# One load's wait, GpSimd's small operations and one low part moved in an eight-core language-model layer

## The chip, the cores and the metric

The kernel runs on all 8 cores of one Trainium2 chip, one sequence of 512 tokens on each, with no traffic between them. The time is that of the slowest core, in device microseconds (us). A profile shows the slowest core of one execution; its span is the time from the first to the last instruction.

## The reference

Eight sequences go through an embedding with a small convolution, one attention layer and one feed-forward layer with quantised weights and inputs. Cut to what matters here:

```python
x = emb_table[sequences] * sqrt(128) + positional_encoding      # 512 tokens x 128
x = transpose(x)                                                # 128 x 512
xc = conv(x, conv_w, 3 taps) + conv_b
y0 = concat([x,  einsum(softmax(x,  axis=1), spos0)])           # tiles 0 and 1 of h
y1 = concat([xc, einsum(softmax(xc, axis=1), spos1)])           # tiles 2 and 3 of h
h = concat([y0, y1], axis=1)                                    # 512 x 512
u = layernorm(h)
z = layernorm(u) * gamma + beta
q, k, v = z @ qkv                                               # each 512 x 512
h = h + u + softmax(causal(q @ k.T / sqrt(512))) @ v @ o_proj
h = h + quantised_feed_forward(layernorm(h))
```

## The kernel before

The rows of h are four tiles of 128 (T = 512, P = 128, NT = 4). The kernel multiplies weights first: qk = Wq Wk^T and vo = Wv Wo, each a sum over four chunks of 128 rows of the weights. For accuracy each float32 operand is split into a high part (`..._hi`) and a low part (`..._lo`, the operand less its high part), and a product is three matmul terms: high by high, high by low and low by high. Term 0, 1 and 2 of `vo_first(c, term)` are these for chunk c of vo; term 1 needs the low part of o and term 2 the low part of v. `vo_first` does output tiles 0 and 1 of vo, `vo_chunk(c)` tiles 2 and 3.

There is no scheduler: the order in which calls stand in each engine's program is the order in which that engine works, and engines wait for each other through semaphores (`wait_ge`) that other engines count up (`then_inc`). An engine stops at a wait; nothing behind it goes ahead.

- SyncE (SP) issues the loads. Wq and Wk of chunks 1 and 2, positions and small tables go first. Then SP waits for a gather and issues chunk 3 of Wq and Wk (`raw_qk`), four chunks of Wv and Wo (`raw_vo`, 512 KB each), gamma and beta, and later the feed-forward weights.
- GpSimd builds constants, issues the four gathers of the token embeddings (`gather`, line 322, semaphores `gathered[0]` to `gathered[3]`), then makes the low parts of Wv (`wv_lo_part`, line 329, counted by `wvo_lo_ready`), then `ln_constants`: for each group of tiles (0; 1 and 2; 3) two operations that give z's scale (lines 343 and 345) and five that give u's scale and bias (lines 346 to 353), each on 128x1 or 128x2 elements. The four `residual` operations (line 358) follow.
- VectorE adds positions to the gathered rows (line 988), makes low parts (line 942, all of them), the statistics of h (`h_statistics`, line 1014; `h_means`, line 1018, counted by `h_moments`) and z (`normalise`, line 1023).
- ScalarE makes the high parts of Wv and Wo together (`weight_hi`, line 435, counted by `wvo_hi_ready`), the exponentials of the two token softmaxes, and copies out of PSUM.
- TensorE does, around the change, `vo_first` (line 731), the second extension of the tokens (`tok_ext(1)`, line 639), `vo_chunk` (line 746), the transposes of z (`z_t`, line 758) and v (`v_tile`, line 769).

Of the kernel before, what the change touches and what calls it, by code (L numbers as in the profile page):

```python
# [41 lines left out]
LN_GROUPS = (slice(0, 1), slice(1, 3), slice(3, 4))  # L42
LN_STEPS = 7
LATE = (0, 1, 2, 3)
# [14 lines left out]
def program(nc, x_idx, emb, pos, conv_w, conv_b, spos, wqk, wvo, gamma, beta, ffn_w, ffn_b, out):  # L59
    with ExitStack() as ctx:  # L60
        def sb(name, shape, dt=F32):
            return ctx.enter_context(nc.sbuf_tensor(name, shape, dt))
# [53 lines left out]
        mv_h = sb("mv_h", [P, NT, 2])  # L116
        ln = sb("ln", [P, LN_STEPS, NT])
        z = sb("z", [P, NT, T])
# [23 lines left out]

        vz, scale_z, ve, r1, scale_u, mr, bias_u = (ln[:, i, :] for i in range(LN_STEPS))
        hsum, sqsum, fve, fr, amax, fxs, yguard, finv = (fsm[:, i, :] for i in range(8))
# [69 lines left out]
        h_moments = sem("h_moments")  # L214
        ln_step = sem("ln_step")
        z_ready = sem("z_ready")
# [52 lines left out]
        def _(sp):  # L269
# [12 lines left out]
            sp.dma_start(spos_f[:, :, :], spos).then_inc(conv_loaded, 16)  # L282
            sp.wait_ge(gathered[2], 16)
            pair(raw_qk, wqk, 3, qk_loaded)
# [18 lines left out]
        def _(pool):  # L303
# [27 lines left out]

            def ln_constants(g):

                rows = LN_GROUPS[g]
                n = g * LN_STEPS  # L340
                m, v = mv_h[:, rows, 0], mv_h[:, rows, 1]
                lone_wait(pool, h_moments, rows.stop)
                pool.tensor_scalar(vz[:, rows], v, 1.0 + EPS, EPS * EPS, ALU.mult, ALU.add).then_inc(ln_step, 1)
                pool.wait_ge(ln_step, n + 1)
                pool.tensor_tensor(scale_z[:, rows], vz[:, rows], minus_half[:, rows], ALU.pow).then_inc(ln_step, 1)
                pool.tensor_scalar(ve[:, rows], v, 1.0, EPS, ALU.mult, ALU.add).then_inc(ln_step, 1)
                pool.wait_ge(ln_step, n + 3)
                pool.tensor_tensor(r1[:, rows], ve[:, rows], minus_half[:, rows], ALU.pow).then_inc(ln_step, 1)
                pool.wait_ge(ln_step, n + 4)
                pool.tensor_scalar(scale_u[:, rows], r1[:, rows], 1.0, 1.0, ALU.mult, ALU.add).then_inc(ln_step, 1)  # L350
                pool.tensor_tensor(mr[:, rows], m, r1[:, rows], ALU.mult).then_inc(ln_step, 1)
                lone_wait(pool, ln_step, n + 6)
                pool.tensor_scalar(bias_u[:, rows], mr[:, rows], -1.0, 0.0, ALU.mult, ALU.add).then_inc(ln_step, 1)

# [50 lines left out]
            gather()  # L405
            for c in range(NT):
                wv_lo_part(c)
            ln_constants(0)
            ln_constants(1)
            ln_constants(2)  # L410
            pool.wait_ge(ln_step, len(LN_GROUPS) * LN_STEPS)
            for i in range(NT):
# [221 lines left out]
        def _(pe):  # L634
# [91 lines left out]
            def vo_first(c, term):  # L726

                pe.wait_ge(*((wvo_hi_ready, c + 1), (wo_lo_ready, c + 1), (wvo_lo_ready, c + 1))[term])
                l, r = ((wvo_hi, wvo_hi), (wvo_hi, wvo_lo), (wvo_lo, wvo_hi))[term]
                for j in range(2):  # L730
                    ins = pe.matmul(vo_bank[j][:, :], l[:, c, 0, cols(j)], r[:, c, 1, :],
                                    start=(c == 0 and term == 0), stop=(c == NT - 1 and term == 2))
                    if c == NT - 1 and term == 2:
                        ins.then_inc(vo_ps, 1)
# [158 lines left out]
            vo_first(3, 0)  # L893
            vo_first(2, 2)
            tok_ext(1)
            vo_first(3, 1)
            vo_first(3, 2)
# [42 lines left out]
        def _(dve):  # L940
# [416 lines left out]
```

## Time and profile before

| | |
|---|---|
| timed runs | 97.37, 92.0 and 91.19 us; median 92.0 |
| profiled execution | 91.01 us |
| its span, slowest core (core 0) | 89.2 us |
| spans of the eight cores | 86.7 to 89.2 us |
| busy: TensorE, VectorE, ScalarE, GpSimd | 79.7, 64.5, 43.0, 42.2 us |

The profiled execution's own time holds the span and what lies around it. A share of busy time is a mean over all stages; what a stage is bound by is read from its timeline. In the timelines quoted below, one row is a group of like instructions that follow each other: its start, how long it lasted, engine, line of the kernel, operation, output and inputs, how many, and in brackets how long the engine was idle before it and who ended that. Buffer numbers are left out of names, so `tr` stands for two PSUM banks and `acc` for four.

### The profile page before, as it was taken

Reading aid. Unit: us, or ns where it says so; the run is one execution under the profiler, and the core shown is the slowest. Engines: PE = TensorE matmul, PEld = TensorE weight load, DVE = VectorE, ACT = ScalarE, POOL = GpSimd, SP = SyncE. Lnnn points to the kernel's source line nnn. Section 1 sums busy time; section 2 is a strip of 40 time slices with the busy share of each in tenths; the row PEclk is TensorE's granted clock in tenths of the full one; section 3 lists DMA queues with packets and bytes.
Section 4 is the critical chain, followed back from the end, with each engine's and each line's share of the span. In section 5 each row is a group of like instructions: output and inputs, shape, how many; then the busy total and the mean of one; then the engine's idle time right before and its main releaser. Section 6 shows DMA issues by size and latency. Waiting matters only on the chain.

```text
span 89.2 us, 1327 instructions; the slowest of 8 cores (86.7 to 89.2 us)
## 1 busy us (share of the span) xinstructions
PE 79.7 (89%) x452; PEld 64.2 (72%) x452; DVE 64.5 (72%) x128; ACT 43.0 (48%) x95; POOL 42.2 (47%) x70
## 2 busy tenths in 40 slices
PE   5995599999999798999999999999999999998700
PEld 5973587768865485878799979889999767864400
DVE  0270879899667778998999299868657737889860
ACT  4240322974989609776082202341268548558200
POOL 5057800002535778889900520029983602677850
PEclk9999999999999999999999999999999999999995
DMA  1899935999999200000000000000000000030045
GB/s 22 285 155 178 323 125 101 220 309 242 279 233 278 110 0 4 0 0 7 7 0 0 0 0 0 0 0 7 0 0 0 0 0 0 0 118 0 0 159 194
DMA packets 4502, 7.49 MB, mean 84 GB/s; under 512 B 976, under 2 KB 2000, under 8 KB 4496
## 3 DMA queue, kind: packets, MB, share of 16 engines
q1 hardware_dynamic: 3936, 6.63, 27.5%
q10 hardware_dynamic: 432, 0.52, 1.6%
q0 software_dynamic: 128, 0.26, 0.9%
q8 instruction: 3, 0.05, 0.2%
q14 instruction: 3, 0.02, 0.1%
HBM read 6.36 MB, written 1.05 MB: 83 GB/s over the span
## 4 chain that ended last, share of the span: by engine, by line
PE 52%; DMA 18%; POOL 8%; issue 7%; ACT 6%; DVE 4%; SPq 1%; DVEq 0%; POOLq 0%
PE acc L639 13%; PE acc L769 13%; DMA raw_vo<-in_wvo 9%; PE tr L795 6%; DMA xs<-in_emb,idx 5%; DMA idx<-in_x_idx 4%; PE acc L866 3%; PE acc L746 3%; PE tok L795 3%; POOL wvo_lo L329 3%; PE acc L822 3%; PE acc L814 3%; PE acc L815 3%; ACT wvo_hi L435 2%; PE tok L758 2%
## 5 line engine op out<-in xcount | busy, mean ns | idle before, releaser
L329 POOL TENSOR_TENSOR wvo_lo<-raw_vo,wvo_hi 128x512 fp32r<-128x512 f32 x4 | 5.2, 1296 | 14.3 <-DVE wvo_lo L942 14.3
L435 ACT ACTIVATE wqk_hi<-acc 128x512 fp32r<-128x512 f32 x8 | 4.8, 598 | 12.9 <-PE acc L639 6.5
L639 PE MATMUL acc<-zt_hi,qk_hi 128*128 128x256 f32 x32 | 9.2, 286 | 0.0
L639 PE MATMUL acc<-zt_hi,qk_lo 128*128 128x256 f32 x32 | 9.0, 281 | 0.0
L639 PE MATMUL acc<-zt_lo,qk_hi 128*128 128x256 f32 x32 | 9.0, 281 | 0.0
L942 DVE TENSOR_TENSOR wqk_lo<-acc,wqk_hi 128x512 fp32r<-128x512 f32 x8 | 5.3, 679 | 3.7 <-ACT wqk_hi L435 3.7
L498 ACT ACTIVATE zt<-tok,bet,gam 128x128 f32<-128x128 f32 x16 | 6.0, 462 | 2.9 <-PE tok L758 2.9
L322 POOL DMA_INDIRECT xs<-in_emb,idx x4 | 4.9, 1216 | 4.1 <-DMA idx<-in_x_idx 3.2
L435 ACT ACTIVATE wqk_hi<-raw_qk 128x512 fp32r<-128x512 f32 x5 | 3.1, 630 | 6.7 <-DMA raw_qk<-in_wqk 6.7
L769 PE MATMUL acc<-vo_hi,zt_hi 128*128 128x512 f32 x16 | 6.4, 399 | 0.0
L715 PE MATMUL acc<-wqk_hi 128*128 128x512 f32 x16 | 4.6, 409 | 2.0 <-DVE wqk_hi L965 1.9
L769 PE MATMUL acc<-vo_hi,zt_lo 128*128 128x512 f32 x16 | 6.3, 397 | 0.0
L769 PE MATMUL acc<-vo_lo,zt_hi 128*128 128x512 f32 x16 | 6.3, 396 | 0.0
L369 POOL TENSOR_SCALAR raw_qk<-raw_qk 128x512 f32<-128x512 f32 x4 | 2.5, 619 | 7.8 <-DVE raw_qk L1198 7.8
L639 PEld LDWEIGHTS acc<-zt_lo,qk_hi 128*128 128x128 f32 x32 | 6.0, 189 | 0.0
L639 PEld LDWEIGHTS acc<-zt_hi,qk_hi 128*128 128x128 f32 x32 | 6.0, 189 | 0.0
L639 PEld LDWEIGHTS acc<-zt_hi,qk_lo 128*128 128x128 f32 x32 | 6.0, 189 | 0.0
L942 DVE TENSOR_TENSOR wqk_lo<-raw_qk,wqk_hi 128x512 fp32r<-128x512 f32 x8 | 5.3, 689 | 0.1
L389 POOL TENSOR_TENSOR raw_qk<-raw_qk,fb_bc 128x512 f32<-128x512 f32 x4 | 5.1, 1280 | 0.4 <-DVE raw_vo L1087 0.4
L435 ACT ACTIVATE wvo_hi<-raw_vo 128x1024 fp32r<-128x1024 f32 x4 | 4.3, 1065 | 1.7 <-DMA raw_vo<-in_wvo 1.7
L715 PEld LDWEIGHTS acc<-wqk_hi 128*128 128x128 f32 x16 | 2.8, 188 | 3.1 <-issue 2.3
L378 POOL TENSOR_SCALAR fsm<-fsm 128x1 f32<-128x1 f32 x4 | 1.0, 254 | 7.9 <-ACT h L534 7.6
(187 smaller groups left out, 241.0 us busy)
## 6 DMA issues: line engine op xcount, KB each, us to landing
raw_vo<-in_wvo SPq DMA_DIRECT2D x4, 512.0 KB, 8.6
raw_qk<-in_wqk SPq DMA_DIRECT2D x5, 256.0 KB, 4.5
raw_qk<-in_ffn_w SPq DMA_DIRECT2D x1, 1024.0 KB, 9.4
out<-raw_vo SPq DMA_DIRECT2D x3, 256.0 KB, 2.2
raw_qk<-in_wqk SPq DMA_DIRECT2D x1, 512.0 KB, 5.0
raw_qk<-in_wqk ACTq DMA_DIRECT2D x1, 256.0 KB, 3.6
pos_sb<-in_pos SPq DMA_DIRECT2D x1, 256.0 KB
fb_bc<-in_ffn_b SPq DMA_DIRECT2D x1, 256.0 KB, 9.6
```

The source lines that it names most:

```text
L322: pool.indirect_dma_start(xs[:, j, :], None, emb, bass.IndirectOffsetOnAxis(ap=idx[:, j:j + 1].bitcast(U32), axis=0)).then_inc(gathered[j] ...
L329: pool.tensor_tensor(wvo_lo[:, c, 0, :], raw_vo[:, c, 0, :], wvo_hi[:, c, 0, :].bitcast(F32), ALU.subtract).then_inc(wvo_lo_ready, 1)
L389: pool.tensor_tensor(h2b[:, i, :], h2[:, i, :], fb_bc[:, :], ALU.add).then_inc(h2b_ready, 1)
L435: return act.activation(dst, src, ACT.Copy, **kw)
L498: ins = act.activation(zt[:, i % 2, c, :], z_bank[i % 2][:, cols(c)], ACT.Identity, bias=bet[:, c:c + 1], scale=gam[:, c:c + 1])
L639: ins = pe.matmul(out_ap, l, r, start=(n == 0), stop=(n == len(terms) - 1))
L715: pe.matmul(acc[j][:, :], l[:, c, 0, cols(j)], r[:, c, 1, :], start=(c == 0 and n == 0), stop=False)
L746: ins = pe.matmul(vo_bank[j][:, :], l[:, c, 0, cols(j)], r[:, c, 1, :], start=(c == 0 and n == 0), stop=(c == NT - 1 and n == 2))
L769: ins = pe.matmul(acc[i % 2][:, :], l[:, c, cols(i)], r[:, c, :], start=(c == 0 and n == 0), stop=(c == NT - 1 and n == 2))
L795: pe.matmul(s_bank[i][:, 0:w], l[:, c, cols(i)], r[:, c, 0:w], start=(c == 0 and t == 0), stop=False)
L814: pe.matmul(o_bank[i][:, :], pt_hi[:, PT_AT[i] + k, :], v_hi[:, k, :], start=(k == 0), stop=False)
L942: return dve.tensor_tensor(dst, full, hi.bitcast(F32), ALU.subtract)
```

## The change

The wait ahead of chunk 3's load goes from gather 2 to gather 0. GpSimd's `ln_constants` is cut into `ln_for_z` (two operations) and `ln_for_u` (five), with a semaphore for each, and these stand between the low parts of Wv. The low part of Wv of chunk 2 moves from GpSimd to VectorE (`wv2_lo_part`), with its own semaphore. VectorE's statistics and means of tiles 1 and 2 move forward. On TensorE the second extension goes behind the second term of chunk 3. `ln_for_u` holds the same five instructions as before, with the same waits for each other.

```diff
+        V_LOW = ((wvo_lo_ready, 1), (wvo_lo_ready, 2), (wv2_lo_ready, 1), (wvo_lo_ready, 3))
...
-            sp.wait_ge(gathered[2], 16)
+            sp.wait_ge(gathered[0], 16)
             pair(raw_qk, wqk, 3, qk_loaded)
             for c in range(NT):
                 pair(raw_vo, wvo, c, vo_loaded)
...
-            def ln_constants(g):
+            def ln_for_z(g):
                 rows = LN_GROUPS[g]
+                lone_wait(pool, h_moments, rows.stop)
+                pool.tensor_scalar(vz[:, rows], mv_h[:, rows, 1], 1.0 + EPS, EPS * EPS, ALU.mult, ALU.add)\
+                    .then_inc(ln_z_step, 1)
+                pool.wait_ge(ln_z_step, g * Z_STEPS + 1)
+                pool.tensor_tensor(scale_z[:, rows], vz[:, rows], minus_half[:, rows], ALU.pow).then_inc(ln_z_step, 1)
+
+            def ln_for_u(g):
...
             constants()
             gather()
-            for c in range(NT):
-                wv_lo_part(c)
-            ln_constants(0)
-            ln_constants(1)
-            ln_constants(2)
-            pool.wait_ge(ln_step, len(LN_GROUPS) * LN_STEPS)
+            wv_lo_part(0)
+            ln_for_z(0)
+            wv_lo_part(1)
+            ln_for_z(1)
+            ln_for_u(0)
+            ln_for_u(1)
+            wv_lo_part(3)
+            ln_for_z(2)
+            ln_for_u(2)
+            pool.wait_ge(ln_u_step, len(LN_GROUPS) * U_STEPS)
...
-                pe.wait_ge(*((wvo_hi_ready, c + 1), (wo_lo_ready, c + 1), (wvo_lo_ready, c + 1))[term])
+                pe.wait_ge(*((wvo_hi_ready, c + 1), (wo_lo_ready, c + 1), V_LOW[c])[term])
...
             vo_first(2, 2)
+            vo_first(3, 1)
             tok_ext(1)
-            vo_first(3, 1)
             vo_first(3, 2)
             vo_chunk(0)
...
+            def wv2_lo_part():
+                sub(wvo_lo[:, 2, 0, :], raw_vo[:, 2, 0, :], wvo_hi[:, 2, 0, :]).then_inc(wv2_lo_ready, 1)
...
-                dve.wait_ge(ln_step, LN_STEPS * (0, 1, 1, 2)[i] + 2)
+                dve.wait_ge(ln_z_step, Z_STEPS * ((0, 1, 1, 2)[i] + 1))
...
             tok_softmax(1)
+            h_statistics(3, 1)
             wo_lo_part(2)
-            h_statistics(3, 1)
+            wv2_lo_part()
+            h_means(3, 1)
+            h_means(3, 2)
+            wo_lo_part(3)
             tok_sel_lo(1)
-            wo_lo_part(3)
             qk_lo_part(0)
             qk_lo_part(1)
-            h_means(3, 1)
-            h_means(3, 2)
             normalise(0)
```

On GpSimd, behind the gathers, stood four low parts of Wv (`wvo_lo<-raw_vo,wvo_hi`) and then all small operations (`ln`):

```order
L329 TENSOR_TENSOR wvo_lo<-raw_vo,wvo_hi 128x512 [waits wo_lo_ready] x4
L343 TENSOR_SCALAR ln<-mv_h 128x1 [waits h_moments]
L345 TENSOR_TENSOR ln<-ln,minus_half 128x1 [waits ln_step]
L346 TENSOR_SCALAR ln<-mv_h 128x1
L348 TENSOR_TENSOR ln<-ln,minus_half 128x1 [waits ln_step]
L350 TENSOR_SCALAR ln<-ln 128x1 [waits ln_step]
L351 TENSOR_TENSOR ln<-mv_h,ln 128x1
L353 TENSOR_SCALAR ln<-ln 128x1 [waits ln_step]
L343 TENSOR_SCALAR ln<-mv_h 128x2 [waits h_moments]
```

and now, in the same place:

```order
L335 TENSOR_TENSOR wvo_lo<-raw_vo,wvo_hi 128x512 [waits wo_lo_ready]
L342 TENSOR_SCALAR ln<-mv_h 128x1 [waits h_moments]
L345 TENSOR_TENSOR ln<-ln,minus_half 128x1 [waits ln_z_step]
L335 TENSOR_TENSOR wvo_lo<-raw_vo,wvo_hi 128x512 [waits wo_lo_ready]
L342 TENSOR_SCALAR ln<-mv_h 128x2 [waits h_moments]
L345 TENSOR_TENSOR ln<-ln,minus_half 128x2 [waits ln_z_step]
L352 TENSOR_SCALAR ln<-mv_h 128x1
L354 TENSOR_TENSOR ln<-ln,minus_half 128x1 [waits ln_u_step]
L356 TENSOR_SCALAR ln<-ln 128x1 [waits ln_u_step]
L357 TENSOR_TENSOR ln<-mv_h,ln 128x1
L359 TENSOR_SCALAR ln<-ln 128x1 [waits ln_u_step]
```

followed, with nothing between, by:

```order
L352 TENSOR_SCALAR ln<-mv_h 128x2
L354 TENSOR_TENSOR ln<-ln,minus_half 128x2 [waits ln_u_step]
L356 TENSOR_SCALAR ln<-ln 128x2 [waits ln_u_step]
L357 TENSOR_TENSOR ln<-mv_h,ln 128x2
L359 TENSOR_SCALAR ln<-ln 128x2 [waits ln_u_step]
L335 TENSOR_TENSOR wvo_lo<-raw_vo,wvo_hi 128x512 [waits wo_lo_ready]
L342 TENSOR_SCALAR ln<-mv_h 128x1 [waits h_moments]
L345 TENSOR_TENSOR ln<-ln,minus_half 128x1 [waits ln_z_step]
```

The fourth low part now stands behind z's and u's operations of the first two groups, and there are three low parts in all. On TensorE, the end of `vo_first` (writes `tr0` and `tr1`), with the second extension (writes `tok0`) and the start of `vo_chunk(0)` (`acc2`), before:

```order
L731 MATMUL tr0<-wvo_hi,wvo_lo 128x512 [waits wvo_lo_ready]
L731 MATMUL tr1<-wvo_hi,wvo_lo 128x512
L639 MATMUL tok0<-sel_hi,spos_hi 128x512 [waits tok_norm,sel_lo_ready]
L639 MATMUL tok0<-sel_lo,spos_hi 128x512
L639 MATMUL tok0<-sel_hi,spos_lo 128x512
L731 MATMUL tr0<-wvo_lo,wvo_hi 128x512 [waits wo_lo_ready]
L731 MATMUL tr1<-wvo_lo,wvo_hi 128x512
L731 MATMUL tr0<-wvo_hi,wvo_lo 128x512 [waits wvo_lo_ready]
L731 MATMUL tr1<-wvo_hi,wvo_lo 128x512
L746 MATMUL acc2<-wvo_hi 128x512 [waits qk_lo_ready]
```

and after:

```order
L741 MATMUL tr0<-wvo_hi,wvo_lo 128x512 [waits wv2_lo_ready]
L741 MATMUL tr1<-wvo_hi,wvo_lo 128x512
L741 MATMUL tr0<-wvo_lo,wvo_hi 128x512 [waits wo_lo_ready]
L741 MATMUL tr1<-wvo_lo,wvo_hi 128x512
L649 MATMUL tok0<-sel_hi,spos_hi 128x512 [waits tok_norm,sel_lo_ready]
L649 MATMUL tok0<-sel_lo,spos_hi 128x512
L649 MATMUL tok0<-sel_hi,spos_lo 128x512
L741 MATMUL tr0<-wvo_hi,wvo_lo 128x512 [waits wvo_lo_ready]
L741 MATMUL tr1<-wvo_hi,wvo_lo 128x512
L756 MATMUL acc2<-wvo_hi 128x512 [waits qk_lo_ready]
```

The extension and the second term of chunk 3 have changed places, and the third term of chunk 2 waits for VectorE's semaphore. On VectorE, from the second token softmax on, before:

```order
L1000 TENSOR_TENSOR ex<-tok,ersum 128x512 [waits tok_rec]
L942 TENSOR_TENSOR wvo_lo<-raw_vo,wvo_hi 128x512 [waits wvo_hi_ready]
L1014 BN_STATS st_h<-h 128x6 [waits h_ready1]
L942 TENSOR_TENSOR sel_lo<-tok,sel_hi 128x512 [waits sel_hi_ready]
L942 TENSOR_TENSOR wvo_lo<-raw_vo,wvo_hi 128x512 [waits wvo_hi_ready]
L1035 SCALAR_TENSOR_TENSOR qk_lo<-acc,qk_hi 128x512 [waits qk_hi_ready] x2
L1018 BN_AGGR mv_h<-st_h 128x2 [waits h_stats] x2
L1023 TENSOR_SCALAR z<-h,mv_h,ln 128x512 [waits ln_step]
L1035 SCALAR_TENSOR_TENSOR qk_lo<-acc,qk_hi 128x512 [waits qk_hi_ready]
```

and after:

```order
L1013 TENSOR_TENSOR ex<-tok,ersum 128x512 [waits tok_rec]
L1027 BN_STATS st_h<-h 128x6 [waits h_ready1]
L952 TENSOR_TENSOR wvo_lo<-raw_vo,wvo_hi 128x512 [waits wvo_hi_ready]
L952 TENSOR_TENSOR wvo_lo<-raw_vo,wvo_hi 128x512
L1031 BN_AGGR mv_h<-st_h 128x2 [waits h_stats] x2
L952 TENSOR_TENSOR wvo_lo<-raw_vo,wvo_hi 128x512 [waits wvo_hi_ready]
L952 TENSOR_TENSOR sel_lo<-tok,sel_hi 128x512 [waits sel_hi_ready]
L1048 SCALAR_TENSOR_TENSOR qk_lo<-acc,qk_hi 128x512 [waits qk_hi_ready] x2
L1036 TENSOR_SCALAR z<-h,mv_h,ln 128x512 [waits ln_z_step]
```

The statistics stand one place further ahead, a low part of chunk 2 is added, and the two aggregates (`mv_h`) stand ahead of chunk 3's low part of Wo and no longer behind two low parts of qk.

## Rows read from the trace of the kernel before

**Rows 1.** The page, section 4: shares of the chain that ended last, by engine.

```profile
PE 52%; DMA 18%; POOL 8%; issue 7%; ACT 6%; DVE 4%; SPq 1%; DVEq 0%; POOLq 0%
```

**Rows 2.** Spans and mean granted clock, cores 0 and 1 of eight.

```profile
core 0: 89.2 us, clock 0.986
core 1: 88.9 us, clock 1.000
```

**Rows 3.** Timeline of TensorE, core 0: start, length, line, output and inputs, [idle before].

```profile
28.87 0.47 PE L639 MATMUL tok<-sel_hi,spos_hi 128*128 128x512 f32 x1
...
29.65 0.63 PE L731 MATMUL tr<-wvo_lo,wvo_hi 128*128 128x512 f32 x2
...
30.81 0.74 PE L731 MATMUL tr<-wvo_hi,wvo_lo 128*128 128x512 f32 x2 [0.54 <-POOL wvo_lo L329]
...
34.13 0.63 PE L746 MATMUL acc<-wvo_hi,wvo_lo 128*128 128x512 f32 x2
...
35.20 0.66 PE L758 MATMUL tok<-ident,z 128*128 128x128 f32 x4 [0.44 <-DVE z L1023]
```

**Rows 4.** Timeline of GpSimd, core 0.

```profile
29.48 1.28 POOL L329 TENSOR_TENSOR wvo_lo<-raw_vo,wvo_hi 128x512 fp32r<-128x512 f32 x1 [1.23 <-DVE wvo_lo L942]
...
31.78 0.20 POOL L346 TENSOR_SCALAR ln<-mv_h 128x1 f32<-128x1 f32 x1
...
33.58 0.19 POOL L343 TENSOR_SCALAR ln<-mv_h 128x2 f32<-128x2 f32 x1
...
34.65 0.19 POOL L346 TENSOR_SCALAR ln<-mv_h 128x2 f32<-128x2 f32 x1
...
36.06 0.65 POOL L350 TENSOR_SCALAR ln<-ln 128x2 f32<-128x2 f32 x1
...
37.33 0.19 POOL L343 TENSOR_SCALAR ln<-mv_h 128x1 f32<-128x1 f32 x1
```

**Rows 5.** Timeline of VectorE, core 0.

```profile
26.18 0.69 DVE L942 TENSOR_TENSOR wvo_lo<-raw_vo,wvo_hi 128x512 fp32r<-128x512 f32 x1 [0.53 <-ACT wvo_hi L435]
...
26.79 0.69 DVE L1014 BATCH_NORM_STATS2 st_h<-h 128x6 f32<-128x512 f32 x1
...
30.51 0.24 DVE L1018 BATCH_NORM_AGGREGATE mv_h<-st_h 128x2 f32<-128x6 f32 x2
...
35.97 0.69 DVE L942 TENSOR_TENSOR zt_lo<-zt,zt_hi 128x512 fp32r<-128x512 f32 x1
```

**Rows 6.** Timelines of VectorE, SP's queue and ScalarE, core 0; chain in order of time.

```profile
12.81 1.22 DVE L988 SCALAR_TENSOR_TENSOR xs<-xs,pos_sb 128x128 f32<-128x128 f32 x4 [0.37 <-DMA xs<-in_emb,idx]
...
13.52 0.33 SPq L271 DMA_DIRECT2D raw_qk<-in_wqk  x1
...
22.26 1.06 ACT L435 ACTIVATE wvo_hi<-raw_vo 128x1024 fp32r<-128x1024 f32 x1 [1.30 <-DMA raw_vo<-in_wvo]
...
14.37 7.87 DMA raw_vo<-in_wvo
```

**Rows 7.** Timelines of ScalarE, VectorE and TensorE, core 1.

```profile
25.16 2.02 ACT L435 ACTIVATE wvo_hi<-raw_vo 128x1024 fp32r<-128x1024 f32 x2
...
26.27 0.69 DVE L942 TENSOR_TENSOR wvo_lo<-raw_vo,wvo_hi 128x512 fp32r<-128x512 f32 x1 [0.54 <-ACT wvo_hi L435]
...
34.80 0.66 PE L758 MATMUL tok<-ident,z 128*128 128x128 f32 x4 [0.43 <-DVE z L1023]
```

**Rows 8.** Page, section 2 (40 slices); TensorE's timeline; one window with its clock.

```profile
PE   5995599999999798999999999999999999998700
...
PEclk9999999999999999999999999999999999999995
...
1.05 3.81 PE L646 MATMUL tr<-q_t 128*128 128x128 bf16 x34 [1.05 <-DVE q_t L1200]
...
9.84 1.16 PE L715 MATMUL acc<-wqk_hi 128*128 128x512 f32 x4 [1.94 <-DVE wqk_hi L965]
...
86.50:87.00 0.50, 0.00 (x0) 0.00 (x0) 0.00 (x0) 0.00 (x0) 0.00 (x0) 0.78 0.59 199
```

More of the change, by code:

```diff
@@ L42 @@
 LN_GROUPS = (slice(0, 1), slice(1, 3), slice(3, 4))
-LN_STEPS = 7
+LN_ROWS = 7
+Z_STEPS = 2
+U_STEPS = 5
 LATE = (0, 1, 2, 3)
@@ L116, in program @@
         mv_h = sb("mv_h", [P, NT, 2])
-        ln = sb("ln", [P, LN_STEPS, NT])
+        ln = sb("ln", [P, LN_ROWS, NT])
         z = sb("z", [P, NT, T])
@@ L141, in program @@
         q_t = sb("q_t", [P, NT, T], BF16)
-        vz, scale_z, ve, r1, scale_u, mr, bias_u = (ln[:, i, :] for i in range(LN_STEPS))
+        vz, scale_z, ve, r1, scale_u, mr, bias_u = (ln[:, i, :] for i in range(LN_ROWS))
         hsum, sqsum, fve, fr, amax, fxs, yguard, finv = (fsm[:, i, :] for i in range(8))
@@ L184, in program @@
         wo_lo_ready = sem("wo_lo_ready")
+        wv2_lo_ready = sem("wv2_lo_ready")
         qk_ps = sem("qk_ps")
@@ L214, in program @@
         h_moments = sem("h_moments")
-        ln_step = sem("ln_step")
+        ln_z_step = sem("ln_z_step")
+        ln_u_step = sem("ln_u_step")
         z_ready = sem("z_ready")
@@ L330, in wv_lo_part @@
                                    ALU.subtract).then_inc(wvo_lo_ready, 1)
-            def ln_constants(g):
+            def ln_for_z(g):
                 rows = LN_GROUPS[g]
-                n = g * LN_STEPS
-                m, v = mv_h[:, rows, 0], mv_h[:, rows, 1]
[L342 to L353, printed above, removed]
@@ new lines, in ln_for_z @@
+                lone_wait(pool, h_moments, rows.stop)
[4 more added lines that the diff above has]
+            def ln_for_u(g):
+                rows = LN_GROUPS[g]
+                n = g * U_STEPS
+                m, v = mv_h[:, rows, 0], mv_h[:, rows, 1]
+                pool.tensor_scalar(ve[:, rows], v, 1.0, EPS, ALU.mult, ALU.add).then_inc(ln_u_step, 1)
+                pool.wait_ge(ln_u_step, n + 1)
+                pool.tensor_tensor(r1[:, rows], ve[:, rows], minus_half[:, rows], ALU.pow).then_inc(ln_u_step, 1)
+                pool.wait_ge(ln_u_step, n + 2)
+                pool.tensor_scalar(scale_u[:, rows], r1[:, rows], 1.0, 1.0, ALU.mult, ALU.add).then_inc(ln_u_step, 1)
+                pool.tensor_tensor(mr[:, rows], m, r1[:, rows], ALU.mult).then_inc(ln_u_step, 1)
+                lone_wait(pool, ln_u_step, n + 4)
+                pool.tensor_scalar(bias_u[:, rows], mr[:, rows], -1.0, 0.0, ALU.mult, ALU.add).then_inc(ln_u_step, 1)
```

## The prediction

> **What bounds the kernel now.** I read the page first. The chain that ended last is 52% TensorE, then 18% DMA and 8% GpSimd [rows 1]. I then read the table of the cores, because the slowest of eight sets the time, and the timeline of each engine on core 0 between 20 and 36 us. TensorE's timeline shows where its stream stops being dense: the product of chunk 3 that waits for GpSimd (line 731, `wvo_hi,wvo_lo`) starts at 30.81, the last pair of `vo_chunk(1)` at 34.13, and the second transposes of z at 35.20 after a wait for VectorE's z [rows 3]. Pairs there are 0.47 apart, so `vo_chunk(1)` was done at 34.60 and 0.60 us were lost. From 35.20 to the end of the span are 54.0 us on core 0; on core 1 it is 34.80 to 88.9, 54.1 us [rows 2, 3, 7]. So everything behind the second transposes is a block of fixed length, and I only have to say when that point comes.
>
> Ahead of it, two things hold TensorE on core 0: GpSimd's `wv_lo_part(3)` at 29.48, for which line 731 waits, and GpSimd's small operations, which come only behind it [rows 4]. Behind those stand the weight loads: ScalarE waited 1.30 us for chunk 1 of v and o [rows 6].
>
> **The change, part by part.**
>
> *The load.* SyncE issued the fourth chunk's load at 13.52, after gather 2, while VectorE could start on gather 0 at 12.81 [rows 6]. All five large loads move ahead by that, 0.7 us; behind them on SP stand only gamma, beta and the feed-forward weights, whose own waits come later. On core 0 the 1.30 us wait of ScalarE shrinks by 0.7. On core 1 it brings nothing: ScalarE splits chunks 2 and 3 there without any idle time before them [rows 7], so it is held by the exponentials and not by a load.
>
> *The low part of v, chunk 2.* One GpSimd operation of about 1.28 us goes [rows 4]; VectorE gets one of 0.61 (from 26.18 to the next start at 26.79) [rows 5]. GpSimd's counter for its own low parts now reaches 3 at chunk 3, and that is what TensorE's last product of chunk 3 waits for.
>
> *The moments.* VectorE's `h_means` moves from 30.51 to right behind the two low parts of chunk 2. On core 0 these start at 26.18, when ScalarE has split that chunk (the statistics of tile 1, another 0.61, fit into the idle time before). So the moments are ready at 26.18 + 0.61 + 0.61 + 0.24 = 27.64, call it M; with the load's 0.7 it is 26.94. On core 1 the low part starts at 26.27 [rows 7], so M is 27.73 with or without the load.
>
> *GpSimd's queue, the term that decides.* Behind M there now stand, in this order, z's two operations for tiles 1 and 2, five operations of u for tile 0, five for tiles 1 and 2, and only then `wv_lo_part(3)`. All of it is serial, each small step waiting for the one ahead. From GpSimd's rows [rows 4]: handoff 0.08 (an estimate from the gaps between its small operations); z for tiles 1 and 2, from 33.58 to the next start at 34.65, 1.07; u for tile 0, from 31.78 to 33.58, 1.80; u for tiles 1 and 2 between 1.80 (if it runs like tile 0's) and 2.68 (34.65 to 37.33, as it ran); the low part 1.28; 0.05 until TensorE starts. The sum is M + 6.08 to M + 6.96. I take 6.08 + 0.46 = 6.54. The 2.68 was measured while VectorE ran z, a cast and zt's low part: a scaling of tiles 1 and 2 took 0.65 at 36.06 where another of the kind, at 33.58, took 0.19 [rows 4], and VectorE was in the low part of zt, two operands from SBUF, at 35.97 [rows 5]. In the new place u runs beside low parts that read PSUM, as tile 0's did, so 1.80 is the nearer row; but z's first operation meets VectorE's low part of chunk 3, again two operands from SBUF, hence one such 0.46. The Trainium skill, page "SBUF — State Buffer", section on how VectorE and GpSimd share a port pair, says that the pair is locked for a whole instruction and that a VectorE instruction with two SBUF inputs blocks a GpSimd one that reads SBUF; the 0.65 against 0.19 agrees. By that rule `wv_lo_part(3)` could also stand behind a z on VectorE, which I leave to the upper end: 0.46 again, M + 7.4.
>
> TensorE therefore starts its last product of chunk 3 at 27.64 + 6.54 = 34.18 on core 0 instead of 30.81. From there to the end of `vo_chunk(1)` are 34.60 - 30.81 = 3.79, dense; z for tile 1 is ready long before, so the old loss of 0.60 goes. The second transposes come at 37.97 instead of 35.20, **2.8 us later**; with the load's 0.7, 2.1 later. On core 1: 27.73 + 6.54 + 3.79 = 38.06 instead of 34.80, 3.3 later, and its span becomes 88.9 + 3.3 = 92.2. Core 1 is then the slowest.
>
> *Swapping the second extension and the second product of chunk 3* costs nothing: both lie ahead of the new wait. TensorE is through with both at M + 0.61 (low part of o, chunk 3) + 0.61 (low part of sel) + 0.07 + 0.78 (the extension, 28.87 to 29.65 [rows 3]) = M + 2.07. It then stands idle until M + 6.54: **4.5 us**. u for tile 3 and its z come no later than before, and the four residuals behind them have, as the z's that they also wait for, more time than before.
>
> *The clock.* The longest gap TensorE has between matmuls now is the 1.94 us ahead of 9.84, and the granted clock stays up in it. In the last two slices of the span, from 84.75 on, TensorE is all but idle, and in 86.50 to 87.00 the clock reads 0.78 [rows 8], on its way from 2.4 to 1.2 GHz. So an idle time of 4.5 us, twice the one that left the clock alone and more than that between the end of matmuls and the fall, will probably cost the clock. What it costs: the 34 small matmuls at the very start, after idling, took 3.81 us, 112 ns each [rows 8], which for 128 columns is the 1.2 GHz rate, although the granted clock is shown as 1.00 there. If TensorE runs 3.8 us at half rate after the stall, it loses half of it, 1.9 us (an estimate; bounds 0, if the clock holds, and 3.8, if it stays low twice as long). The Trainium skill, page "TensorE: Matmul & The Clock Gate", section "The HAM clock gate", has the throttled level as the default that only activity releases; the fall after the last matmul agrees.
>
> **The sum.** 92.2 + 1.9 = 94.1 us span. The profiled execution of before took 91.01 for its span of 89.2, so 1.8 lies outside: 95.9. The lowest timed run of before, 91.19, stands 0.2 above the profiled one and the median, 92.0, 1.0 above; I add 0.2 and say **96.1 us**.
>
> **The rivals.**
>
> *The stall without the clock.* Everything as above, but the clock holds at 1.00 through 4.5 us. For it speaks the 1.94 us gap; against it that the clock fell in the slice from 86.50, some 2 us after the last matmuls. Time: 92.2 + 2.0 = 94.2, some 2.4% slower than 92.0.
>
> *No stall: faster.* GpSimd's small operations really fit into a gap, and `wv_lo_part(3)` is ready when TensorE comes. Then TensorE goes on at M + 2.07 = 29.71, or 29.0 with the load's 0.7, in place of 30.81; with the 0.60 saved at the second transposes that is 1.7 to 2.4 us: 91.2 less that, 88.8 to 89.5. It decides from the point at which the u operations end no later than 1.33 ahead of M + 2.07, that is at M + 0.74, where z's alone need M + 1.15. Only if the moments came 4.5 us earlier against everything else would it hold. Nothing in the rows offers that; what is left for it is that I misjudge what the rows of GpSimd mean.
>
> *The load meets the gathers.* The load is let go while gathers 1 to 3 are still on the DMA engines, and the tokens, for which everything in the token path waits, come late. For it: on core 0 the third gather was through only at 13.52, 0.7 after the first [rows 6]. Against: the load's own transfer enters the chain of waits only at 14.37, 0.85 after the first of the issues at 13.52 [rows 6]. If the last gather is pushed back by such a 0.7, it adds at most 0.7 to M: 96.8. The Trainium skill, page "DMA: Bandwidth & Descriptors", section "Queues, rings and completion order", says the DMA engines take turns between queues packet by packet, so gathers would share and not wait for the whole load.
>
> *The change of the load does nothing.* If gather 0 lands with gather 2, M stays; this is already core 1's case and in the forecast.
>
> **How the numbers follow.** Stall and lower clock 0.63 (96.1), stall with a steady clock 0.20 (94.2), the gathers on top 0.06 (96.8), no stall 0.11 (89.2). Low end: shortest queue (6.08), clock steady, and some of the load's gain on the slowest core: 93.2. High end: M + 7.4 and 3.8 for the clock: 92.2 + 0.9 + 3.8 + 2.0 = 98.9, of which I keep 98.4. Two per cent, about what a measurement of this kernel tells from no change, is 90.2 to 93.8. Slower: 0.63 + 0.06 + 0.15 of the steady clock's 0.20; same: the other 0.05 and 0.04 of the last case; faster: 0.07.
>
> **What would show it.** In the changed kernel's trace: GpSimd's third low part of v starting some 5 us after VectorE's second and third aggregates, with ten u operations between; TensorE idle some 4.5 us ahead of its last product of chunk 3, released by GpSimd; no wait at the second transposes of z; 54 us from there to the end, plus what the clock takes; the granted clock down to half for some us from about 33 us on. I am wrong if the low part of chunk 3 stands ahead in time of u, if TensorE's wait is under 2 us, or if the clock shows no fall; and the load's part is wrong if the first weights of v land as late as before on core 0.

## The result, and the profile after

The changed kernel is slower: the ratio of its time to that of the kernel before is 1.064, interval 1.043 to 1.084. The runs compared took 96.40 and 97.03 us, those of before 90.64 to 92.0; the median of all its four runs is 97.45 us. Every comparison in this document leaves out runs in which the cores of a die show a lower clock and runs over 1.5% above the fastest of their kernel, here the profiled execution (98.92 us) and one of 97.88 us; core 3 ended last in both, in the profiled one 2.4 us behind all others, for a reason told below.

The shares of the chain that ended last, here core 3's, which answer to [rows 1], and the spans that answer to [rows 2], with core 3:

```profile
PE 53%; DVE 12%; DMA 12%; POOL 8%; issue 7%; ACT 3%; SPq 0%; DVEq 0%; POOLq 0%
```

```profile
core 0: 93.8 us, clock 0.961
core 1: 94.7 us, clock 0.962
...
core 3: 97.1 us, clock 0.959
```

TensorE's and GpSimd's shares are those of before (53 for 52%, and 8%); VectorE's is 12 for 4% and DMA's 12 for 18%. They do not name the cause. The timeline of TensorE on core 0, around the place of [rows 3], does:

```profile
29.02 0.39 PE L649 MATMUL tok<-sel_hi,spos_lo 128*128 128x512 f32 x1
34.10 1.22 PE L741 MATMUL tr<-wvo_hi,wvo_lo 128*128 128x512 f32 x2 [4.70 <-POOL wvo_lo L335]
35.12 0.63 PE L756 MATMUL acc<-wvo_hi 128*128 128x512 f32 x1
35.55 0.63 PE L756 MATMUL acc<-wvo_lo,wvo_hi 128*128 128x512 f32 x1
...
39.98 0.60 PE L768 MATMUL tok<-ident,z 128*128 128x128 f32 x4
```

Where TensorE went on after 0.54 us before, it now stands for 4.70 us until GpSimd's low part of v, chunk 3, is there. Behind the stop single products start 0.43 apart; before, a pair took 0.47. The second transposes of z (39.98) come 4.8 us later than in [rows 3] and have no wait. From there to the end are 53.8 us (93.8 - 39.98), where 54.0 stood before.

The chain on core 0 in order of time (start, length, what) shows who filled the 4.70 us; it answers to [rows 4] and [rows 5]:

```profile
26.85 0.17 DVE mv_h L1031 x2
...
27.21 0.52 POOL ln L342
...
27.80 0.70 POOL ln L345
...
28.59 0.20 POOL ln L352
...
28.86 0.56 POOL ln L354
...
29.50 0.46 POOL ln L356
...
30.58 0.20 POOL ln L352
...
30.86 0.71 POOL ln L354
...
32.49 1.56 POOL wvo_lo L335
...
34.10 1.22 PE tr L741 x2
```

The moments are ready at 27.0 (lines 1031). Then z's two operations (342, 345), u for tile 0 (from 352 at 28.59) and u for tiles 1 and 2 (from 30.58) run one behind the other, and only at 32.49 the low part (335), for which TensorE waits. It took 1.56, beside VectorE's z for tiles 1 and 2:

```profile
31.94 0.99 DVE L1036 TENSOR_SCALAR z<-h,mv_h,ln 128x512 f32<-128x512 f32 x2
```

The granted clock on core 0 in windows of 2 us (third number from the end):

```profile
30.00:32.00 2.00, 0.00 (x0) 0.00 (x0) 1.85 (x5) 0.04 (x1) 1.54 (x6) 0.95 0.12 21
32.00:34.00 2.00, 0.00 (x0) 0.00 (x0) 0.93 (x3) 0.00 (x0) 1.82 (x2) 0.50 0.01 4
...
36.00:38.00 2.00, 2.00 (x7) 1.51 (x6) 0.00 (x0) 0.00 (x0) 1.70 (x5) 0.50 0.02 4
38.00:40.00 2.00, 2.00 (x11) 1.69 (x10) 0.00 (x0) 1.23 (x4) 1.08 (x2) 0.84 0.00 0
40.00:42.00 2.00, 2.00 (x13) 1.69 (x12) 1.65 (x4) 2.00 (x6) 0.00 (x0) 1.00 0.00 0
```

In the stop it fell from 2.4 to 1.2 GHz (0.50), and it was still there from 36 to 38 us, with TensorE at work again since 34.10. Idle times of 4.45 to 4.81 us and a fall stand on all eight cores; from TensorE's restart to the second transposes of z are 5.3 to 6.5 us, mean 5.85.

The load went as its line says: SP issued it at 12.79 on core 0, and ScalarE's wait for chunk 1 of v and o shrank from 1.30 [rows 6] to 0.69:

```profile
12.79 0.33 SPq L277 DMA_DIRECT2D raw_qk<-in_wqk  x1
```

```profile
21.63 1.06 ACT L445 ACTIVATE wvo_hi<-raw_vo 128x1024 fp32r<-128x1024 f32 x1 [0.69 <-DMA raw_vo<-in_wvo]
```

On core 3 it did something else. Timelines of GpSimd (the fourth gather's issue), of SP and of VectorE (positions added to the gathered rows):

```profile
11.72 0.94 POOL L328 DMA_INDIRECT xs<-in_emb,idx  x1 [0.27 <-issue]
```

```profile
11.80 0.33 SPq L277 DMA_DIRECT2D raw_qk<-in_wqk  x1
12.18 1.98 SPq L277 DMA_DIRECT2D raw_vo<-in_wvo  x4
```

```profile
13.00 0.29 DVE L1001 SCALAR_TENSOR_TENSOR xs<-xs,pos_sb 128x128 f32<-128x128 f32 x1 [0.51 <-DMA xs<-in_emb,idx]
18.53 0.29 DVE L1001 SCALAR_TENSOR_TENSOR xs<-xs,pos_sb 128x128 f32<-128x128 f32 x1 [5.24 <-DMA xs<-in_emb,idx]
```

SP let the load go at 11.80, while GpSimd was still issuing the fourth gather (11.72 to 12.66). That gather's rows landed only at 18.5; the latest on any core of the kernel before was 14.27. VectorE, and behind it the whole token path, stood 5.24 us.

### The profile page after: what moved, and what is told of

Read it like the earlier page. It is cut to its first block, busy times and chain, and to the rows that moved or that the text cites. A ratio compares the mean times of both kernels' runs of the same rounds, so it can differ in the third digit from the quotient of the medians.

```text
span 97.1 us, 1327 instructions; the slowest of 8 cores (93.2 to 97.1 us)
## 1 busy us (share of the span) xinstructions
PE 81.5 (84%) x452; PEld 66.4 (68%) x452; DVE 65.6 (68%) x129; ACT 42.9 (44%) x95; POOL 40.2 (41%) x69
## 3 DMA queue, kind: packets, MB, share of 16 engines
HBM read 6.36 MB, written 1.05 MB: 76 GB/s over the span
## 4 chain that ended last, share of the span: by engine, by line
PE 53%; DVE 12%; DMA 12%; POOL 8%; issue 7%; ACT 3%; SPq 0%; DVEq 0%; POOLq 0%
PE acc L649 12%; PE acc L779 12%; DMA xs<-in_emb,idx 7%; PE acc L756 7%; PE tr L805 5%; DMA idx<-in_x_idx 5%; PE acc L876 3%; PE tok L805 3%; POOL xs L328 3%; PE acc L832 2%; PE acc L824 2%; PE acc L825 2%; PE tok L768 2%; POOL wvo_lo L335 2%; DVE wvo_lo L952 1%
## 5 line engine op out<-in xcount | busy, mean ns | idle before, releaser
L335 POOL TENSOR_TENSOR wvo_lo<-raw_vo,wvo_hi 128x512 fp32r<-128x512 f32 x3 | 4.1, 1380 | 13.4 <-DVE wvo_lo L952 13.4
L741 PE MATMUL tr<-wvo_hi,wvo_lo 128*128 128x512 f32 x8 | 3.2, 484 | 4.6 <-POOL wvo_lo L335 4.6
L1041 DVE CAST zt_hi<-zt 128x512 fp32r<-128x512 f32 x4 | 2.2, 541 | 7.0 <-ACT zt L508 7.0
L364 POOL TENSOR_SCALAR h<-h,ln 128x512 f32<-128x512 f32 x4 | 3.0, 766 | 6.1 <-DVE z L1036 6.0
```

The source lines that it names most:

```text
L335: pool.tensor_tensor(wvo_lo[:, c, 0, :], raw_vo[:, c, 0, :], wvo_hi[:, c, 0, :].bitcast(F32), ALU.subtract).then_inc(wvo_lo_ready, 1)
```

## The experiments

Each ratio is to the kernel before on the same chip, where that took 90.3 to 91.7 us, and 91.7 to 92.8 beside the last experiment.

### The load's line undone

```diff
-            sp.wait_ge(gathered[0], 16)
+            sp.wait_ge(gathered[2], 16)
```

> The changed kernel with one line undone: chunk 3's load waits for gather 2 again. My theory (the GpSimd queue ahead of the third low part of v stops TensorE for some 4.7 us, and the clock that falls in that stop costs some 1.8 more; the late gather costs a single core): the stop of 4.4 to 4.8 us and the fall of the clock stay on every core, the last gather lands by 14.3 us on all cores, no core is 2 us behind the rest, and the time is 95.5 to 96.7 us. Rival (the load that meets the gathers makes the slow-down): the time falls to 91.5 to 92.5 us.

Measured: 96.68, 97.05 and 97.70 us, ratio 1.069 (1.051 to 1.088). The stop is there on every core (4.46 to 4.81 us), and the clock fell on all:

```profile
33.48 1.22 PE L741 MATMUL tr<-wvo_hi,wvo_lo 128*128 128x512 f32 x2 [4.54 <-POOL wvo_lo L335]
```

The last tokens came by 14.2 us on all cores. Two of the three times lie above the 95.5 to 96.7 us that I expected. The load is not what makes the kernel slower in these runs.

### The low part of chunk 3 ahead of z and u of tiles 1 and 2

```diff
             wv_lo_part(1)
-            ln_for_z(1)
             ln_for_u(0)
-            ln_for_u(1)
             wv_lo_part(3)
+            ln_for_z(1)
+            ln_for_u(1)
```

> The changed kernel with GpSimd's order altered: the low part of v of chunk 3 stands ahead of z and u of tiles 1 and 2, behind u of tile 0; the early load stays. My theory: TensorE's stop ahead of the last product of chunk 3 is under 1.5 us, the granted clock stays at 1.00 between 30 and 42 us, and the time is 90 to 92 us, up to 93 where a core's last gather lands late. Rival (the early load makes the slow-down): 95 to 97 us, as the changed kernel.

Measured: 89.62, 89.91, 90.72 and 90.73 us, ratio 0.992 (0.983 to 1.000). Everything else of the change is in. On core 0 GpSimd and TensorE now read:

```profile
28.02 1.30 POOL L335 TENSOR_TENSOR wvo_lo<-raw_vo,wvo_hi 128x512 fp32r<-128x512 f32 x1
```

```profile
29.07 0.39 PE L649 MATMUL tok<-sel_hi,spos_lo 128*128 128x512 f32 x1
29.38 0.73 PE L741 MATMUL tr<-wvo_hi,wvo_lo 128*128 128x512 f32 x2
```

No stop there, no fall of the clock behind it, and the low part took 1.30 where VectorE was in operations on PSUM. This order of the same calls, with u of tile 0 first, then the low part, then z and u of tiles 1 and 2, takes some 7% off. Core 2's last tokens came at 15.53, and that core ended last (88.1 us against 86.0 to 87.2).

### The stop filled with work

```diff
+            def filler(count):
+                for _ in range(count):
+                    pe.matmul(tok[1][:, :], wvo_hi[:, NT - 1, 0, cols(0)], wvo_hi[:, NT - 1, 1, :], start=True, stop=True)
...
             tok_ext(1)
+            filler(18)
             vo_first(3, 2)
```

> The changed kernel with 18 more products of 128x512 on TensorE, whose result is thrown away, behind the second extension and ahead of the last product of chunk 3, some 4.2 us of work in the stop. The queue on GpSimd is not touched. My theory (a part of the loss is the clock): the last product of chunk 3 starts where it did, at 34 to 35 us, the granted clock stays at 1.00 from 30 to 42 us, the pairs of vo's later products are 0.47 apart and not 0.86, and the time falls by 1.4 to 2.0 us to some 95 us (fast runs of the changed kernel: 96.4 to 97.0). Rival (the stop costs its length and the clock nothing): the time stays within 0.4 us.

Measured: 94.97, 95.93 and 95.97 us, ratio 1.048 (1.028 to 1.069). TensorE on core 0, and a window of it:

```profile
30.66 4.29 PE L666 MATMUL tok<-wvo_hi 128*128 128x512 f32 x18
35.39 0.73 PE L746 MATMUL tr<-wvo_hi,wvo_lo 128*128 128x512 f32 x2 [0.45 <-POOL wvo_lo L335]
...
39.16 0.60 PE L773 MATMUL tok<-ident,z 128*128 128x128 f32 x4
```

```profile
36.00:38.00 2.00, 2.00 (x12) 1.66 (x11) 0.00 (x0) 0.02 (x1) 1.53 (x6) 1.00 0.00 0
```

The clock holds, and from restart to second transposes are 3.77 us (39.16 - 35.39), 2.1 less than the 5.88 of the changed kernel; on the eight cores they are 3.77 to 3.80. The times gained only about 1.1 us (means 95.62 and 96.72), less than the 1.4 to 2.0 expected: in the profiled execution core 2, whose last tokens came at 16.37, ended last. So this experiment left the clock's price to be measured without late gathers, which the experiment before the last does.

### The load's line alone, on the kernel before

```diff
-            sp.wait_ge(gathered[2], 16)
+            sp.wait_ge(gathered[0], 16)
```

> The kernel before with one line of the change alone: chunk 3's load waits for gather 0. My theory: no stop and no fall of the clock; chunk 3's load and the first weights of v start up to 0.7 us earlier, the last gather lands later on some cores, and the time is 91 to 93 us, worse than before where the slowest core is one with a late gather. Rival (the early load makes the slow-down): 95 to 97 us.

Measured: 91.95 and 93.24 us, too few runs for an interval; before on this chip 90.38 to 91.52. A third, 93.92 us, is left out of the comparison; in it core 0 ended 2.7 us behind the others. There is no stop at the last product of chunk 3 and no fall behind it. Cores 2, 4 and 7 had late tokens, and core 7 (91.4 us; the others 87.5 to 90.0) set the time:

```profile
10.69 1.46 POOL L322 DMA_INDIRECT xs<-in_emb,idx  x1 [0.27 <-issue]
```

```profile
11.82 0.33 SPq L271 DMA_DIRECT2D raw_qk<-in_wqk  x1
```

```profile
16.89 0.29 DVE L988 SCALAR_TENSOR_TENSOR xs<-xs,pos_sb 128x128 f32<-128x128 f32 x1 [4.29 <-DMA xs<-in_emb,idx]
```

There TensorE stood 3.76 us for the tokens, and the clock fell in another place than in the changed kernel:

```profile
17.24 0.33 PE L656 MATMUL tr<-ident,xs 128*128 128x128 f32 x1 [3.76 <-DVE xs L988]
```

```profile
18.00:20.00 2.00, 2.00 (x6) 1.39 (x5) 1.93 (x6) 2.00 (x10) 0.00 (x0) 0.50 0.97 324
```

So the price of a late gather can hold a fall of the clock too.

### Half the queue

```diff
             ln_for_u(0)
-            ln_for_u(1)
             wv_lo_part(3)
+            ln_for_u(1)
```

> The changed kernel with only u of tiles 1 and 2 (five small operations) moved behind the third low part of v on GpSimd: the dose. My theory (TensorE's stop is the queue's length): the stop shrinks by what those five take, 1.8 to 1.9 us, to 2.7 to 3.0 us; if the clock then holds, the time falls by 1.9 + 2.1 to some 92.5 to 93 us, if it falls as before, by 1.9 alone to some 94.6 to 95 us, and the trace says which. Rival (the stop comes from something else than the number of operations in the queue): a stop above 4 us and 96 us or more.

Measured: 94.26, 94.52 and 95.42 us, ratio 1.036 (1.029 to 1.044). The stop is 2.09 to 2.50 us, under the 2.7 to 3.0 that I expected. In the mean it shrank from 4.63 to 2.25; 1.9 of that is u, and 0.30 the low part, which no longer meets z on VectorE (1.26 instead of 1.56 on core 0); the other 0.2 is not assigned. The clock fell on cores 1, 5 and 7 and held on the five others. Cores 0 and 5 (restart, second transposes; a window of core 5):

```profile
32.38 0.73 PE L741 MATMUL tr<-wvo_hi,wvo_lo 128*128 128x512 f32 x2 [2.11 <-POOL wvo_lo L335]
...
36.16 0.60 PE L768 MATMUL tok<-ident,z 128*128 128x128 f32 x4
```

```profile
34.21 0.87 PE L741 MATMUL tr<-wvo_hi,wvo_lo 128*128 128x512 f32 x2 [2.09 <-POOL wvo_lo L335]
...
39.56 0.60 PE L768 MATMUL tok<-ident,z 128*128 128x128 f32 x4
```

```profile
36.00:38.00 2.00, 2.00 (x7) 1.51 (x7) 0.00 (x0) 0.00 (x0) 1.59 (x5) 0.50 0.00 0
```

From restart to transposes are 3.78 on core 0 and 5.35 on core 5, after stops of the same length. The slowest core here, number 5 with 93.6 us, is one of the three with the lower clock. It also had late tokens (15.61) and a first fall behind its wait for them (0.50 from 18 to 20 us), so its time is not the price of the half queue alone; the stops and the two lengths behind them are.

### The order of the second experiment with the load back

```diff
-            sp.wait_ge(gathered[0], 16)
+            sp.wait_ge(gathered[2], 16)
```

> The order of GpSimd in which the low part of chunk 3 stands ahead of z and u of tiles 1 and 2, with chunk 3's load behind gather 2 as before. My theory (the early load brings at most 0.7 us to a core and holds back the last gather of some): no last gather after 14.4 us on any core, no stop of TensorE over 1 us, and 89.2 to 90.4 us, at or below the 89.6 to 90.7 us of the same order with the early load. Rival (the gain of that order came from the early load): 91 to 91.6 us, as before.

Measured: 89.45, 89.61 and 90.04 us, ratio 0.985 (0.977 to 0.993). This is the fastest version, a little faster than the kernel before. Last tokens by 14.0 us, no wait of TensorE at the last product of chunk 3:

```profile
29.99 0.39 PE L649 MATMUL tok<-sel_hi,spos_lo 128*128 128x512 f32 x1
30.29 0.73 PE L741 MATMUL tr<-wvo_hi,wvo_lo 128*128 128x512 f32 x2
```

### Only part of the load early

On the second experiment's kernel:

```diff
             sp.wait_ge(gathered[0], 16)
             pair(raw_qk, wqk, 3, qk_loaded)
+            sp.wait_ge(gathered[3], 16)
             for c in range(NT):
```

> The same order of GpSimd, but only chunk 3 of Wq and Wk (512 KB) goes behind gather 0; the four chunks of Wv and Wo (2 MB) wait for the last gather. My theory (the last gather lands late because of what was let go ahead of it, so less ahead means less delay): no last gather later than 15 us on any core, and 89.3 to 90.7 us, with the first weights of v up to 0.7 us later than with gather 2. Rival (any load let go ahead of the last gather holds it back, whatever its size): some cores in eight have their last tokens after 15 us, and the time is as with the early load, or worse.

Measured: 90.47, 91.22, 91.26, 91.36 and 91.60 us, ratio 1.001 (0.996 to 1.007). My expectation missed; the rival's held. With only 512 KB let go ahead, core 7 had its last tokens at 16.90, and the other 2 MB waited for them:

```profile
11.43 1.28 POOL L329 DMA_INDIRECT xs<-in_emb,idx  x1 [0.27 <-issue]
```

```profile
12.39 0.33 SPq L277 DMA_DIRECT2D raw_qk<-in_wqk  x1
16.89 1.74 SPq L277 DMA_DIRECT2D raw_vo<-in_wvo  x4
```

```profile
16.90 0.29 DVE L1002 SCALAR_TENSOR_TENSOR xs<-xs,pos_sb 128x128 f32<-128x128 f32 x1 [3.72 <-DMA xs<-in_emb,idx]
```

### The load behind the last gather

On the sixth experiment's kernel:

```diff
-            sp.wait_ge(gathered[2], 16)
+            sp.wait_ge(gathered[3], 16)
```

> GpSimd's order with the low part of chunk 3 ahead, the load of chunk 3 behind the last gather instead of gather 2. My theory (what holds back the last gather is a load let go while it is still ahead of its transfers; behind gather 2 nothing is held any more): the last tokens come as with gather 2, by 14.4 us on every core, the load goes 0.3 to 1.0 us later, and the time is the same within 0.6 us, 89.2 to 90.6 us. Rival (even behind gather 2 the load slows the last gather, so waiting for it pays): 88.5 to 89.2 us.

Measured: 90.37, 90.81 and 91.59 us, ratio 0.998 (0.987 to 1.008). Last tokens as with gather 2, by 14.0 us, read from a profiled execution of 97.38 us that is not one of these three; nothing more is to be had there. One time lies in the 89.2 to 90.6 us that I expected, the two others 0.2 and 1.0 us above, and the interval overlaps that of the sixth experiment; whether the later load costs something stays open.

### The second extension back in its place

On the sixth experiment's kernel:

```diff
-            vo_first(3, 1)
             tok_ext(1)
+            vo_first(3, 1)
```

> The low part of chunk 3 ahead, the load behind gather 2, and the second extension of the tokens again ahead of the second term of chunk 3. My theory (the swap alone costs and brings nothing): the same within 0.5 us, 89.2 to 90.5 us, and no wait over 0.5 us at the extension. Rival (the swap is what lets TensorE go through without a stop): 0.6 us or more at the extension and the gain on the kernel before gone, 90.6 to 91.3 us.

Measured: 90.48 us, one run that can be compared, so no ratio. The profile of that run has no wait over 0.15 us at the extension and 88.7 us for the slowest core. It fits a swap that costs and brings nothing, and by time alone decides little.

### Four low parts on GpSimd again

On the sixth experiment's kernel:

```diff
-        V_LOW = ((wvo_lo_ready, 1), (wvo_lo_ready, 2), (wv2_lo_ready, 1), (wvo_lo_ready, 3))
+        V_LOW = ((wvo_lo_ready, 1), (wvo_lo_ready, 2), (wvo_lo_ready, 3), (wvo_lo_ready, 4))
...
-            ln_for_u(0)
+            wv_lo_part(2)
             wv_lo_part(3)
             ln_for_z(1)
+            ln_for_u(0)
...
-            wv2_lo_part()
```

> The low part of chunk 3 ahead, the load behind gather 2, and the low part of v of chunk 2 back on GpSimd, all four low parts ahead of z of tiles 1 and 2 and of u. My theory (what matters is that no small operation stands ahead of a low part for which TensorE waits; GpSimd has room for the fourth): no stop over 0.5 us ahead of the last product of chunk 3, 89.2 to 90.6 us. Rival (GpSimd is too slow for four, so the move to VectorE is what is worth something): a stop of 0.6 to 1.3 us there and 90.6 us or more.

Measured: 90.27 and 90.30 us, ratio 0.991 (0.982 to 1.000). The trace lists no wait at the last product of chunk 3 on any core. The low part of chunk 2 was not in need of another engine; the order of the small operations was what counted.

### The stop filled with work, the load back

The filler of the third experiment and the wait for gather 2 of the first.

> The changed kernel with the load behind gather 2 and with the 18 products, whose result is thrown away, in TensorE's stop: the price of the clock without late gathers. My theory (the lower clock costs some 2.1 us between TensorE's restart and z's second transposes: 5.3 to 6.5 us there in the changed kernel, 3.8 with the products of the first try): 94.4 to 95.3 us, against 96.7, 97.1 and 97.7 us of the fast runs of the changed kernel with the load behind gather 2; last tokens by 14.4 us on all cores. Rival (the first try gained only 1.1 us by its times because the clock is worth no more than that): 95.6 to 96.4 us.

Measured: 94.81, 95.13, 95.15 and 95.27 us, ratio 1.045 (1.037 to 1.053). Against the first experiment, whose queue and load are the same, the mean is 2.05 us less (95.09 against 97.14). That agrees with the 2.1 us in the rows of the third experiment. No timeline of these four runs is kept (the profiled execution took 103.73 us); that the clock held in them is read from their cores' mean granted clocks, 0.979 to 1.000, where the three of the first experiment had 0.947 to 0.980.

### The load behind the issue of the fourth gather

On the second experiment's kernel:

```diff
             sp.wait_ge(gathered[0], 16)
+            sp.wait_ge(gathers_issued, 1)
...
             gather()
+            pool.sem_inc(gathers_issued, 1)
```

> The low part of chunk 3 ahead of z and u of tiles 1 and 2, and chunk 3's load behind gather 0 and behind a count that GpSimd gives once it has issued its fourth gather. My theory (the last gather lands late on exactly those cores on which SyncE lets the load go before GpSimd has finished issuing that gather: 17 of 48 cores so far, all after 14.5 us, while 31 others, with the same early wait, were through by 14.2): the load goes at 12.0 to 13.3 us, no last tokens after 14.4 us on any core, and 89.0 to 90.3 us, at or below the 89.5 and 90.0 us with gather 2. Rival (the order of these two events only goes along with something else, such as a late table of indices): cores with the last tokens after 14.5 us remain, and 90 to 91 us.

Measured: 90.19 and 90.64 us, ratio 0.990 (0.982 to 0.998). On seven cores the load went after the fourth gather's issue, and their last tokens started by 14.4. On core 7 the count came before that issue was over (11.38 + 1.25 = 12.63), SP went at 12.30, and the tokens were late again:

```profile
11.38 1.25 POOL L330 DMA_INDIRECT xs<-in_emb,idx  x1 [0.27 <-issue]
```

```profile
12.30 0.33 SPq L278 DMA_DIRECT2D raw_qk<-in_wqk  x1
```

```profile
15.31 0.29 DVE L1004 SCALAR_TENSOR_TENSOR xs<-xs,pos_sb 128x128 f32<-128x128 f32 x1 [2.17 <-DMA xs<-in_emb,idx]
```

So the edit missed its aim on that core, and the link between the two events held once more. Over the seven profiles in which the load waits for gather 0 there are 56 cores: on 18 SP let the load go before the end of GpSimd's row of the fourth gather, and all 18 had their last tokens between 14.5 and 18.5; on 38 it went later, and all had them by 14.4. Over the seven profiles with gather 2 or 3, 56 cores, it never went earlier, and all had them by 14.3. So the early wait is what makes tokens late. That it does so by the order of the two issues is supported by this but not shown by an edit that sets that order alone.

The DMA packets kept in these traces show two parts of the delay. A fourth gather is 32 packets. On core 1 of the kernel before the first began 0.69 us after the end of GpSimd's row, all 32 began within 0.52 us, and none of SP's queue began among them. On core 3 of the changed kernel the first came 2.60 us after the row's end (15.26), and the 32 were spread over 2.84 us, with 183 packets of SP's queue among them. On the 18 late cores they were spread over 1.05 to 2.84 us, with 39 to 203 of SP's among them; on the 94 others over 0.38 to 1.32, with 0 to 42. On six of the 18 the first packet also came late, 1.73 to 2.60 us after the row's end; on the other twelve it came after 0.68 to 0.99, as on the cores that were not late (0.67 to 1.38). Why it came late on the six stays open.

## Why the prediction was right, and where it missed

**The moments.** Foretold for 26.94 on core 0 and 27.73 on core 1; the aggregates were through at 27.01 and 27.88.

**GpSimd's queue.** This was the deciding term and its mechanism held: the low part stood behind z and ten operations of u, and putting it ahead took the whole loss away (second experiment). Its size was a little short: M + 7.09 instead of M + 6.54, inside the M + 7.4 kept for the upper end. The 0.55 are 0.28 at the low part (1.56 for 1.28, the port case that I left to the upper end), 0.19 and 0.11 at the two groups of u, 0.12 at the handoff from VectorE, less 0.15 at z. The rule in the Trainium skill, page "SBUF — State Buffer", on the shared port pair agrees with the first of these: 1.56 beside VectorE's z, 1.30 and 1.26 where z was not running. Since z reads one tile it falls not under the two SBUF inputs named in the prediction but under the page's other case: its section "Who interferes with whom" has `tensor_scalar`, which z is, among the operations that can take the pair.

**TensorE's stop.** 4.5 us foretold, 4.45 to 4.81 measured. On core 0 the closeness is in part luck: the stop ended 0.55 us later behind M than foretold and also began 0.32 later (29.40, M + 2.39 instead of M + 2.07).

**The clock.** 1.9 us foretold, with bounds 0 and 3.8; 2.1 by the rows and 2.05 by the times of the run with filled stop. The rival with a steady clock is out. On core 0 the clock came back between 38 and 40 us, with products running since 34.10. This agrees with the Trainium skill, page "TensorE: Matmul & The Clock Gate", section "The HAM clock gate", by which the throttled level is the default and activity releases it.

**The fixed block.** 53.8 us on cores 0 and 1, for 54.0 and 54.1. Core 1's span was to be 94.1 and was 94.7. That core 1 would be the slowest did not hold: core 3 was in the profiled execution, and cores 6 and 5 in the two runs compared.

**The swap and the low part on VectorE.** Neither showed a price in the order without the stop, as taken, as far as one time of the ninth experiment and two of the tenth can tell.

**The load: the step that failed.** I gave the early load 0.7 us of gain on core 0 and, as a rival with a chance of 0.06, at most 0.7 us of delay for the last gather. The gain is there (12.79, and 0.61 less wait on ScalarE). The delay was mis-sized and too cheap in chance: on three of eight cores of the profiled execution the last tokens came at 15.2 or later, on core 3 4.3 us behind the latest of before (18.53 and 14.27), and that core's 97.1 us set the time. Not each late core loses by it: on core 1 they came at 15.25 for 14.27, and ScalarE's first operation on the tokens still started at 15.96, before at 16.09. I had taken the bound from core 0, where gathers and load did not meet. The packets show that gather and load did share the DMA engines, which is the rule that I cited from the Trainium skill, page "DMA: Bandwidth & Descriptors", section "Queues, rings and completion order"; what I had wrong is what such sharing costs. The late first packets on six cores are not explained by it. In all, the fourth gather of core 3 took 6.8 us from the start of its issue (11.72 to 18.51), although it is a quarter of 256 KB.

Beside the stop this step counts for little in the times, as the first experiment is no faster than the changed kernel. Without the stop it probably counts for more than the ratios say, as these leave out runs over 1.5% above the fastest. The second experiment had eight runs in which no core's mean clock was under 0.96, and four of them, at 91.78, 91.90, 95.10 and 97.40 us, are left out; the median of the eight is 91.3 us. The same order with the load back, the sixth experiment, had four such runs, the highest 90.99, with a median of 89.8. That late gathers made those four is likely and not shown, as only one execution of the kernel has a trace.

In sum, against the 91.1 us of before: the order without a stop and with the load back brings 1.5%, some 1.4 us. Against that order, the stop takes 4.6 us by rows, 7.09 less the 2.46 behind M at which TensorE goes on in the sixth experiment (30.29 - 27.83), and 5.4 by times (the eleventh's 95.09 less the sixth's mean of 89.70), and the clock takes 2.1 more. The 0.8 between the two figures for the stop stays open.

## What to carry to other kernels

An operation that is short but waits for a late result does not fit into a gap of an in-order queue when something needed sooner stands behind it: count from the moment its input is ready, add everything in the queue, and compare with when the next engine needs the last entry. A stop of the main engine may cost more than its length: here the clock fell in it on all eight cores and took 2.1 us more. And a load that is let go earlier is to be held against every transfer that is still being issued, on each core, not on the one profiled.

## What the runs showed of the hardware that was not expected

- A gather behind a load of 512 KB or 2.5 MB that was let go during the gather's issue landed up to 4 us later than otherwise. The shortest lead of the load was 0.12 us (last tokens at 14.64), its shortest lag 0.07 us (13.85). On all 18 such cores the gather's packets were spread out among the load's, and on six they also began 1.73 to 2.60 us after the issue.
- GpSimd's count behind an indirect gather can be given before the gather's row ends: by 12.30 for a row that ended at 12.63.
- TensorE's idle times of 2.09 to 2.50 us cost the clock on three of eight cores and not on five; 2.09 us did and 2.11 us did not. A wait of 2.97 us for tokens on core 3 of the changed kernel did not either (1.00 from 18 to 22 us), and one of 3.76 us on core 7 of the fourth experiment did.
